# Moving GpSimd's bf16 splits behind given heads of r, and TensorE's turn of 1/(1-|q|^2) behind both products with V

### What is the reference?

```python
q = _hyperbolic_project(_shape(query @ Wq.T + bq, B, L), curvature)
k = _hyperbolic_project(_shape(query @ Wk.T + bk, B, L), curvature)
v = _hyperbolic_project(_shape(query @ Wv.T + bv, B, L), curvature)
q = q * jax.nn.sigmoid(radial_weights)[None]
dist2 = q_norm2 + k_norm2_t - 2.0 * jnp.einsum('bhld,bhsd->bhls', q, k)
denom = jnp.maximum((1.0 - q_norm2) * (1.0 - k_norm2_t), EPS)
dist = jnp.arccosh(jnp.maximum(1.0 + 2.0 * dist2 / denom, 1.0 + EPS)) / (sqrt_c + EPS)
attn = jax.nn.softmax(-dist / math.sqrt(HEAD_DIM), axis=-1)
out = jnp.einsum('bhls,bhsd->bhld', attn, v)
```

### Which lines change?

In the tile g = 2, TensorE's `turn_rq` goes from ahead of the first product with V to behind the second; ScalarE's `keep_rq` goes from ahead of the four logarithms to behind the third. GpSimd's splits of the next batch, which stood between the DMA issues of the tile g = 2, now begin in the tile g = 1 behind its DMA issues, each piece behind a wait for r of a given head of the next tile; the last piece (the low part of k) and the scalars stand behind the DMA issues of the tile g = 2.

```diff
@@ TensorE
-                if g == 2 and pre:
-                    turn_rq((i - g) // QT + 1, i - 1 if has(-2) else 0)
                 if has(-1):
                     weigh(i - 1, 0)
                 if has(1):
                     scores(i + 1, 1)
                 if has(-1):
                     weigh(i - 1, 1)
+                if g == 2 and pre:
+                    turn_rq((i - g) // QT + 1, i - 1 if has(-2) else 0)
@@ ScalarE
-                if g == 2 and pre:
-                    keep_rq((i - g) // QT + 1)
                 for j in range(GH):
                     if has(0):
                         head_log(i, j)
+                    if j == 2 and g == 2 and pre:
+                        keep_rq((i - g) // QT + 1)
@@ GpSimd
                 b = (i - g) // QT + 1
-                late = g == 2 and pre
-                if late:
-                    need(pool, "u_done", 8 * i + 8, alone=True)
-                    split_highs(b, i - 3 if has(-4) else None)
                 if has(0):
                     add(i, 0)
-                if late:
-                    split_middles(b)
...
-                if late:
-                    split_lows(b, 0, True)
                 if has(0):
                     add(i, 1)
-                if late:
-                    split_lows(b, 1, True)
...
                 if has(0):
                     add(i, 2)
                     add(i, 3)
+                if g == 1 and pre:
+                    need(pool, "r_done", 4 * i + 6, alone=True)
+                    split_highs(b, i - 2 if has(-4) else None)
+                    need(pool, "r_done", 4 * i + 7, alone=True)
+                    split_middles(b)
                 if g == 2 and pre:
+                    need(pool, "r_done", 4 * i + 5, alone=True)
+                    split_lows(b, 1, True)
                     split_scalars(b)
                 if has(0):
                     gather_v(i, g)
+                if g == 1 and pre:
+                    need(pool, "r_done", 4 * i + 8, alone=True)
+                    split_lows(b, 0, True)
```

### What does the profiler show before the change?

How to read it: one execution, slowest core, us unless ns; L and a number is a source line. 1 busy time by engine, 2 the same in 40 slices (tenths; PEclk the granted TensorE clock), 3 DMA queues, 4 the chain that set the end, 5 groups by cost and what they waited for, 6 DMA issues and landing times. The chain is left out here.

```text
span 1722.4 us, 12901 instructions
## 1 busy us (share of the span) xinstructions
PE 1088.1 (63%) x3638; PEld 474.3 (28%) x3638; DVE 1333.5 (77%) x2234; ACT 1150.8 (67%) x876; POOL 485.5 (28%) x460
## 2 busy tenths in 40 slices
PE   2254455665765676566566565566407988979897
PEld 1010111222222222222222222223204454454544
DVE  5887688899899889888888978753584968969721
ACT  1497997997999799799799799994103333333331
POOL 3114314214114212421411401110362452624400
PEclk8566676666766676667666676676757989999999
DMA  1776996897788888798688778871000000000000
GB/s 41 173 168 148 183 187 137 185 182 164 153 176 163 168 174 167 152 193 169 137 183 182 157 154 177 181 155 65 0 0 0 1 0 13 0 1 13 0 13 13
DMA packets 107077, 194.96 MB, mean 113 GB/s; under 512 B 74080, under 2 KB 85088, under 8 KB 86496
## 3 DMA queue, kind: packets, MB, share of 16 engines
q0 software_dynamic: 18432, 134.23, 38.2%
q1 hardware_dynamic: 88544, 59.55, 15.5%
HBM read 40.39 MB, written 2.36 MB: 25 GB/s over the span
## 5 line engine op out<-in xcount | busy, mean ns | idle before, releaser
L1348 DVE SCALAR_TENSOR_TENSOR u<-scores,u 128x1024 f32<-128x1024 f32 x256 | 301.3, 1219 | 77.5 <-PE scores L442 75.0
L454 PE MATMUL bc_pv<-w,v_group 128*9 128x512 f32 x1024 | 263.1, 663 | 46.3 <-ACT w L807 46.3
L1329 DVE TENSOR_SCALAR u<-recip_q_bc,recip_k 128x512 f32<-128x512 f32 x512 | 238.7, 529 | 35.9 <-DMA v<-u 30.3
L807 ACT ACTIVATE w<-w,curvature_sb 128x2048 f32<-128x2048 f32 x128 | 245.8, 1990 | 0.4
L442 PE MATMUL scores<-op_qk 64*128 64x512 bf16 x512 | 182.8, 476 | 96.1 <-DVE u L1348 86.2
L801 ACT ACTIVATE w<-v 128x2048 f32<-128x2048 f32 x128 | 234.2, 1898 | 0.7 <-DMA v<-u 0.3
L676 PE MATMUL scores<-u,qk_rows 128*128 128x512 f32 x512 | 221.5, 595 | 0.0
L1069 POOL DMA_DIRECT2D v<-u x128 | 114.9, 941 | 278.6 <-ACT u L782 213.0
L1357 DVE SCALAR_TENSOR_TENSOR v<-u 128x2048 f32<-128x2048 f32 x64 | 161.7, 2530 | 0.0
L785 ACT ACTIVATE v<-v 128x2048 f32<-128x2048 f32 x64 | 120.3, 1901 | 38.9 <-DVE v L1357 38.9
L676 PEld LDWEIGHTS scores<-u,qk_rows 128*128 128x128 f32 x512 | 98.0, 192 | 124.2 <-issue 122.7
(11 more groups left out here) (268 smaller groups left out, 1911.6 us busy)
## 6 DMA issues: line engine op xcount, KB each, us to landing
v<-u POOLq DMA_DIRECT2D x128, 1024.0 KB, 9.6
recip_q_bc<-recip_q_rows SPq DMA_DIRECT2D x32, 1024.0 KB, 5.4
op_qk<-qk_rows SPq DMA_TRANSPOSE x128, 4.8
qk_rows<-in_h SPq DMA_DIRECT2D x2, 1024.0 KB
out_x<-x_res SPq DMA_DIRECT2D x8, 256.0 KB, 2.2
x_in<-in_x SPq DMA_DIRECT2D x24, 64.0 KB, 3.5
qk_rows<-in_w SPq DMA_DIRECT2D x3, 256.0 KB
u<-in_x SPq DMA_DIRECT2D x8, 64.0 KB, 2.1
```

What stands on the lines that cost most here:

```text
L454: ins = nc.tensor.matmul(BCPV[32 * j:32 * j + HD + 1, :], VG[:, kt, j, :], W[:, j, kt * SEQ:(kt + 1) * SEQ], start=(kt == 0), stop=(kt == ...
L807: nc.scalar.activation(W[:, j, :], W[:, j, :], ACT.Exp, scale=NEGS2 if j in TWO_ROOTS else NEGS).then_inc(S["e_done"], 1)
L1329: ins = nc.vector.tensor_scalar(U[:, j, kt * SEQ:(kt + 1) * SEQ], RAS[:, j, :], rb, 1.0 / EPS, ALU.mult, ALU.min)
L1348: nc.vector.scalar_tensor_tensor(u, SC[half][:].rearrange("p a b -> p (a b)"), 0.0, u, ALU.max, ALU.mult).then_inc(S["u_done"], 1)
```

### How fast was the old version?

| what | value |
|---|---|
| time, median of 3 runs | 1728.14 us (1726.93 to 1731.4) |
| profiled execution, its own time | 1724.19 us |
| its span | 1722.4 us |
| PE, DVE, ACT, POOL busy | 1088.1, 1333.5, 1150.8, 485.5 us |
| one r of a quarter of a head (L1329, DVE) | mean 529 ns |
| one u of half a head (L1348, DVE) | mean 1219 ns |
| one v of a head (L1357, DVE) | mean 2530 ns |

### What happened to the run time?

Run time went down by 3.0%.

The changed kernel takes 1676.31 us (median of 4 runs, 1673.36 to 1680.03). Beside it the kernel before took 1727.54 us; the ratio is 0.9703, 95% interval 0.9676 to 0.9731, so 51 us less. The profiled execution took 1676.69 us, with a span of 1674.9 us.

What follows compares the result with a forecast made beforehand. ScalarE was taken to bound the kernel where the change acts; its two waits in the tile g = 2 should shrink by 1.90 + 5.35 - 0.45 = 6.8 us a batch, 48 in seven: 1728 - 48 = 1680 us, range 1664 to 1702.

Steps and rivals of the forecast that it cites:

- What bounds, and where: Attention: ScalarE bounds, nine tenths busy except in the tile g = 2, where it waits 1.90 us and then 5.35 us.
- The step that failed: Tile g = 2: first product with V ahead of the turn shrinks both ScalarE waits, 6.8 us a batch, 48 in seven.
- the two waits of the sum: ScalarE's waits in the attention: 59.4 us over 24 and 16.1 us over seven, bounding the gain at 75 us.
- The step that was mis-sized: Tile g = 2: splits moved beside u free 3 to 4 us of VectorE, little of it credited to the end.
- The strongest way to the other side: u stretched beside splits by 3.6 us at four pieces: some 50 us slower, near 1775 us; chance of slower 0.04.

### Why the forecast time held, and where its reasons did not

Forecast were 1680 us, 48 us less; measured were 1676.31 us, 51 us less than the 1727.54 us beside it (ratio 0.9703, interval 0.9676 to 0.9731). The time held, but by luck: two errors in its working cancelled. In what follows, a tile is a quarter of a batch; in the third of the four, the tile g = 2, the next batch is prepared. r is VectorE's product of the reciprocals, u is r times the squared distances, v is made from u for ScalarE's roots; the splits are GpSimd's cutting of the next batch's q and k into bf16 parts.

**The main cause.** The gain has two halves of about equal size, and both shorten chiefly the same stretch, the tile g = 2 (39.96 to 32.64 us, the mean of six batches): TensorE's first product with V, for which ScalarE's logarithms wait, no longer stands behind the turn of the reciprocals, and VectorE's first r in that tile, no longer beside the splits, fell from 5.25 to 1.67 us. With TensorE's turn and ScalarE's copy moved alone the kernel took 1705.03 us against 1731.64 us (ratio 0.9866, 0.9836 to 0.9897); with GpSimd's splits moved alone 1701.42 us (0.9838, 0.9801 to 0.9874). The two gains, 1.34% and 1.62%, make up the 2.97% of both.

**What bounds, and where: right.** ScalarE bounds the attention. In the batch read here it lost 1.90 us ahead of its copy of the reciprocals and 5.35 us ahead of the logarithms; after the change nothing and 0.76 us. A batch went from 139.62 to 132.80 us.

**The step that failed: the whole 6.8 us were put down to the turn.** The forecast took 1.90 + 5.35 - 0.45 us as the gain of letting the first product with V go ahead of the turn. But the product stood behind two things that ended 2.3 us apart. Before the change VectorE's first r lasted 5.25 us because GpSimd's splits ran beside it (1.68 us with the splits alone moved away); VectorE's copy of the turned y1, the feed-forward's input, stands behind that r, and TensorE's up and gate products behind the copy. The norms and reciprocals that the turn needs stand behind the same r. This is the copy in VectorE's timeline of the kernel before, then TensorE's timeline (start, length, instruction, idle before):

```profile
701.12 0.28 DVE L1405 COPY y_t<-small 128x128 f32<-128x128 f32 x1
```

```profile
701.45 1.65 PE L491 MATMUL wide<-y_t,w_up_sb 128*128 128x128 f32 x6 [4.89 <-DVE y_t L1405]
702.89 1.49 PE L498 MATMUL small<-y_t,w_gate_sb 128*128 128x128 f32 x6
706.35 0.42 PE L432 MATMUL turn<-ident_f,recip_q 128*64 128x128 f32 x1 [1.97 <-DVE recip_q L1314]
706.70 5.62 PE L454 MATMUL bc_pv<-w,v_group 128*9 128x512 f32 x16
```

Without the turn in front, the product could begin at 702.89 + 1.49 = 704.38 us, 2.3 us earlier, no more. That is what moving the turn and its copy alone showed: the product began right behind the gate products, ScalarE still waited 4.48 us for it, and the kernel gained 23 us, not 48. Over the attention, with both parts, the two waits of the sum fell from 59.4 and 16.1 us to 39.1 us together, by 36 us and not by 48. The longer wait in the list named the engine that came last; the row ahead of it on that engine, 4.89 us of waiting for VectorE's copy, was there to be read.

**The step that was mis-sized: little was credited to the splits.** The forecast freed 3 to 4 us of VectorE and gave them no time at the end. Measured is 28 us for the splits alone, 4 us a batch. The reason given, that ScalarE would wait a microsecond or two for v instead, did not come: for the second v of that tile it waits 0.82 us, where it had waited 1.00 us before, and its waits for v fell in all by 6.7 us (38.9 to 32.2). The two errors cancelled: 6.8 us a batch forecast for one part stood for the 6.8 us that both gave.

**The strongest way to the other side did not come.** u beside the splits was feared to stretch as r did. It did not stretch at all: all 256 u last 1.21 to 1.23 us, before and after, though 60 of them ran beside GpSimd's work after the change. r does: a quarter of it, 0.48 us in the median, took up to 3.97 us before, and that one lasted across five instructions of GpSimd in a row. When the splits kept their new tiles but lost their waits for r, they fell beside r again (4.39 and 4.91 us), and the kernel took 1722.5 us (ratio to before 0.9964, 0.9932 to 0.9995). So without the four waits, which only make GpSimd start later, some 45 of the 51 us are lost by the ratios. Of this 3.4 us a batch stand in the tile g = 1, where an r was stretched in every batch; in the tile g = 2 late loads of the input x, which held GpSimd 35.1 us in all, may have a part that was not separated. The Trainium skill, SBUF — State Buffer, section "Who interferes with whom", says that a VectorE instruction with at most one SBUF input and outside the two-port modes does not contend with GpSimd, and that `tensor_scalar` can enter such a mode where its operands allow it; by that rule u, which reads one of its two inputs from PSUM, is safe and r, a `tensor_scalar`, may not be, and the trace agrees with 1.21 to 1.23 us for the one and 0.42 to 3.97 us for the other.

**Whether the splits cost through the copy of y1 or through VectorE's list and the DMA issues.** With the turn moved, the splits in their old place and y1 copied ahead of the first r, the wait ahead of the logarithms vanished and the kernel was no faster than with the turn moved alone (0.9872, 0.9839 to 0.9906, against 0.9866): ScalarE waited for the fourth sum's DMA (1.88 us) and for v (1.43 and 1.81 us) instead. So putting one wait aside is not enough; r stretched on VectorE and issues late on GpSimd hold the same tile by other ways. How much each of these two is worth was not separated; late loads of x that cost that trace some 17 us blur it further.

**Given back.** The tiles g = 3 and g = 0 got 1.0 and 0.3 us longer. In the tile g = 3 of that batch ScalarE waits 1.90 us for the first product, where it waited 0.45 us; VectorE there waits 0.63 us for a sum's DMA ahead of its first r, where it did not wait before.

### What carries over to other kernels?

When an engine waits for another, read the other one's rows upstream of the wait: a second hold may end just ahead of the one that the wait names (here 2.3 us), and one stretched instruction may stand upstream of both; removing either alone shows only its own part. GpSimd's work on SBUF belongs beside VectorE instructions that were never seen stretched (here the ones that read PSUM), and a semaphore wait that delays GpSimd to that place can be worth more than an early start: splits moved without it did worse than splits left where they were. Test a two-part change part by part even where its total comes out as forecast.

### What did the hardware show beside that?

The first product with V has the same 16 matmuls everywhere, and lasted 6.41, 5.62, 4.99 and 4.40 us. The windows of TensorE (stretch, length, busy time, granted clock, DMA share, GB/s) give the clock: with the splits alone, before, with the turn alone, and after (there followed by the second product and by the up and gate products in front):

```profile
688.87:695.28 6.41, 6.41 (x18) 0.56 0.83 172
```

```profile
706.70:712.32 5.62, 5.62 (x18) 0.64 1.00 208
```

```profile
690.33:695.32 4.99, 4.99 (x18) 0.72 1.06 220
```

```profile
672.12:676.52 4.40, 4.40 (x18) 0.81 1.02 212
677.42:681.03 3.61, 3.61 (x18) 1.00 0.56 116
669.26:672.20 2.94, 2.94 (x14) 0.50 1.00 206
```

The level 1.00 is 2.4 GHz, and 0.50, granted while the up and gate products ran in front, is 1.2 GHz; the clock rose within the first product. In the two slower ones TensorE had sat idle for some 2 us between the gate products and the turn, in the two faster ones the product followed without a gap. So part of what the turn in front cost may be the length of the product itself: 5.62 - 4.40 = 1.2 us in these batches. That the gap does it is not shown: over the seven batches the product lasted 4.84 to 6.08 us before and 4.11 to 5.22 us after, and the two without a gap differ from each other (4.99 and 4.40 us). The forecast's 5.35 us of wait held this length without naming it.
